# Token mixing in four row tiles, and a first head whose keys and first queries are float32 products

### What is the reference?

```python
W = weights[condition]                       # 16 conditions, 32x32 each
q = einsum('bct,bcd->bdt', x, W)             # mixes the 32 tokens of each sequence
qkv = q @ w_qkv.T                            # 32 query heads, 8 key/value heads of 128
scores = einsum('bskgd,btkd->bkgst', qh, kh) / sqrt(128)      # causal
attn = einsum('bkgst,btkd->bskgd', softmax(scores), vh)
x = x + attn @ w_dense.T
y = x @ W2.T + 0.5 * (x @ A[label]) @ B.T
x = x + y @ (scale * (qweight - zero_point)).T + bias
```

### What does the change do?

- A sequence's mixing matrix stays a 32x32 block (mixer) on its own 32 partitions. Each mixing product reads 32 rows, and four of them, with a PSUM bank each, stand side by side in the array. The pick adds up over four shifted one-hot products, 64 in place of 16. The rows of x are no longer permuted.
- ACT copies the mixed tokens unscaled to SBUF (C32). The first head's keys and first queries are one float32 product each of unscaled tokens and weights; what was scaling ahead of them is one factor at their eviction (evict_by).
- Mixed tokens are then scaled and split from C32; POOL makes the low part of the last tile and scales the first values' weights. The first values come after the first queries.
- The first key and value weights are loaded by two transfers. The bound "first" is of x alone; "kv0" is new. WARM_LONG goes from 4 to 8 fillers, and the eight of WARM_KEYS are gone. A few steps of heads 0 and 1 on DVE and ACT change places.

```diff
-    WARM, WARM_LONG, WARM_KEYS = 5, 4, 8
+    WARM, WARM_LONG = 5, 8
...
-        bd = sb("bd", [P, NT, TB, S])
+        pick = sb("pick", [P, B, 2 * S - RC])
+        mixer = sb("mixer", [P, NT, S])
...
+        C32 = ASEL[:, :, :, :].rearrange("p c b r -> p c (b r)")
...
-        EVENTS = {"first": (("x", "kv"), NT + 1), "q0": (("q",), 3), "kv1": (("kv",), 2), "q1": (("q",), 3), "d0": (("d",), 3)}
+        EVENTS = {"first": (("x",), NT), "kv0": (("kv",), 2), "q0": (("q",), 3), "kv1": (("kv",), 2), "q1": (("q",), 3), "d0": (("d",), 3)}
...
+        def eviction(i, t):
+
+            if i == 0 and t == KT:
+                return evict_by[:, 0:1]
+            if i == 0 and t == QT:
+                return evict_by[:, 1:2]
+            return EVICT
...
+            sp.dma_start(RQ[:, 0, 0, :], w_heads[0, 0, :, 0, :]).then_inc(s["k_in"], 16)
+            sp.dma_start(RQ[:, 0, 1, :], w_heads[0, 0, :, 1, :]).then_inc(rq_in[0][0], 16)
...
+            tail, scaled_tail = slice(TOK - P, TOK), APART[:, :, :].rearrange("p b r -> p (b r)").rearrange("p (c t) -> p c t", c=NC)
+            pool.wait_ge(s["c_full"], TB * NT // 2)
+            pool.wait_ge(s["scaled"], event_number("first") + 1)
+            pool.tensor_scalar(scaled_tail, C32[:, :, tail], scale["first", "x"], 1.0, ALU.mult, ALU.mult).then_inc(s["tail_scaled"], 1)
+            pool.wait_ge(s["tail_scaled"], 1)
+            pool.wait_ge(s["c_hi"], NT)
+            pool.tensor_tensor(CHL[:, 1, :, tail], scaled_tail, CHL[:, 0, :, tail], ALU.subtract).then_inc(s["tail_lo"], 1)
+            pool.wait_ge(s["v0_hi"], 1)
+            pool.tensor_scalar(RQ[:, 0, 1, :], RQ[:, 0, 1, :], scale["kv0", "kv"], 1.0, ALU.mult, ALU.mult).then_inc(s["v0_scaled"], 1)
             pool.wait_ge(s["v0_scaled"], 1)
...
+            def mixed_full(half):
+                tiles = slice(2 * half, 2 * half + 2)
+                act.wait_ge(s["c_done"], half + 1)
+                for j in range(TB):
+                    act.activation(C32.rearrange("p c (n j d) -> p n j c d", n=NT, j=TB)[:, tiles, j, :, :],
+                                   pC[half][j][:, 0:256].rearrange("p (n c d) -> p n c d", c=NC, d=S), ACT.Copy
+                                   ).then_inc(s["c_full"], 1)
+
             def mixed_high(n):
-                act.wait_ge(s["c_done"], n + 1)
-                if n == 0:
-                    act.wait_ge(s["scaled"], event_number("first") + 1)
-                act.activation(CHL[:, 0, :, n * P:(n + 1) * P], pC[n][:, :].rearrange("p (c d) -> p c d", c=NC),
-                               ACT.Copy, scale=scale["first", "x"]).then_inc(s["c_hi"], 1)
+                tile = slice(n * P, (n + 1) * P)
+                act.wait_ge(s["c_full"], TB * (n // 2 + 1))
+                act.activation(CHL[:, 0, :, tile], C32[:, :, tile], ACT.Copy, scale=scale["first", "x"]).then_inc(s["c_hi"], 1)
...
+            for half in range(NT // 2):
+                mixed_full(half)
+            act.wait_ge(s["scaled"], event_number("first") + 1)
             for n in range(NT):
                 mixed_high(n)
-            act.activation(WQ[0][:, 0, 1, :], RQ[:, 0, 1, :], ACT.Copy, scale=scale["first", "kv"])
-            act.activation(RQ[:, 0, 1, :], RQ[:, 0, 1, :], ACT.Copy, scale=scale["first", "kv"]).then_inc(s["v0_scaled"], 1)
             projected(0, KT)
+            act.wait_ge(s["scaled"], event_number("kv0") + 1)
+            act.activation(WQ[0][:, 0, 1, :], RQ[:, 0, 1, :], ACT.Copy, scale=scale["kv0", "kv"]).then_inc(s["v0_hi"], 1)
             act.wait_ge(s["scaled"], event_number("q0") + 1)
-            for t in range(2):
-                act.activation(WQ[0][:, 0, 2 + t, :], RQ[:, 0, 2 + t, :], ACT.Copy, scale=scale["q0", "q"]
-                               ).then_inc(s["first_hi"], 1)
+            act.activation(WQ[0][:, 0, 3, :], RQ[:, 0, 3, :], ACT.Copy, scale=scale["q0", "q"]).then_inc(s["q1_hi"], 1)
+            projected(0, QT)
+            split(2)
             projected(0, VT)
-            split(2)
-            projected(0, QT)
             split(2)
             projected(0, QT + 1)
             projected(0, QT + 2)
...
-                dve.scalar_tensor_tensor(CHL[:, 1, :, tile], pC[n][:, :].rearrange("p (c d) -> p c d", c=NC),
-                                         scale["first", "x"], CHL[:, 0, :, tile], ALU.mult, ALU.subtract
-                                         ).then_inc(s["c_lo"], 1)
+                dve.scalar_tensor_tensor(CHL[:, 1, :, tile], C32[:, :, tile], scale["first", "x"], CHL[:, 0, :, tile],
+                                         ALU.mult, ALU.subtract).then_inc(s["c_lo"], 1)
+
+            def evict_scale(n, e, g):
+
+                dve.tensor_scalar(evict_by[:, n:n + 1], scale[e, g], scale["first", "x"], EVICT, ALU.mult, ALU.mult
+                                  ).then_inc(s["evict_ready"], 1)
+                dve.wait_ge(s["evict_ready"], n + 1)
...
+            dve.tensor_tensor(pick[:, :, S - RC:S], hot_cond[:, :].unsqueeze(2).to_broadcast([P, B, RC]),
                               hot_row[:, :].unsqueeze(1).to_broadcast([P, B, RC]), ALU.mult).then_inc(s["pick_ready"], 1)
-            dve.tensor_tensor(diag[:, :], count[:, 0:TB], seq.to_broadcast([P, TB]), ALU.is_equal).then_inc(s["hot_ready"], 1)
-            dve.wait_ge(s["hot_ready"], 3)
             dve.wait_ge(s["picked"], 1)
             picked = pS[:, 0:NT * S].rearrange("p (n d) -> p n d", n=NT)
-            for n in range(NT):
-                dve.tensor_tensor(bd[:, n, :, :], picked[:, n, :].unsqueeze(1).to_broadcast([P, TB, S]),
-                                  diag[:, :].unsqueeze(2).to_broadcast([P, TB, S]), ALU.mult).then_inc(s["bd_ready"], 1)
+            dve.tensor_scalar(mixer[:, :, :], picked, 1.0, None, ALU.mult).then_inc(s["mixer_ready"], 1)
...
+            dve.wait_ge(s["k_in"], 16)
             pair_max(("w", 0, 0))
             scales("first")
-            dve.tensor_scalar(WQ[0][:, 0, 0, :], RQ[:, 0, 0, :], scale["first", "kv"], None, ALU.mult).then_inc(s["k0_hi"], 1)
-            dve.wait_ge(s["k0_hi"], 1)
-            low(WQ[0][:, 1, 0, :], RQ[:, 0, 0, :], WQ[0][:, 0, 0, :], "first_lo", scale["first", "kv"])
-            for n in range(NT):
-                mixed_low(n)
             pair_max(("w", 0, 1))
+            scales("kv0")
+            evict_scale(0, "kv0", "kv")
+            mixed_low(0)
+            mixed_low(1)
             pair_max(("w", 0, 2))
+            projected(0, KT)
+            scales("q0")
+            evict_scale(1, "q0", "q")
+            mixed_low(2)
+            dve.wait_ge(s["q1_hi"], 1)
+            low(WQ[0][:, 1, 3, :], RQ[:, 0, 3, :], WQ[0][:, 0, 3, :], "q1_lo", scale["q0", "q"])
+            projected(0, QT)
             invert("first")
             chained(dve.tensor_scalar(pxs[:, :], power["first", "x"], SHIFT ** 2 * EVICT ** -1 / WSCALE ** 2, None, ALU.mult))
-            scales("q0")
-            projected(0, KT)
-
-            def first_queries_low(t):
-                dve.wait_ge(s["first_hi"], 1 + t)
-                low(WQ[0][:, 1, 2 + t, :], RQ[:, 0, 2 + t, :], WQ[0][:, 0, 2 + t, :], "first_lo", scale["q0", "q"])
-
-            first_queries_low(0)
-            first_queries_low(1)
+            pair_max(("w", 1, 0))
             projected(0, VT)
-            pair_max(("w", 1, 0))
-            projected(0, QT)
             scales("kv1")
...
-                    last = mm(pS[q * S:(q + 1) * S, n * S:(n + 1) * S], pick[:, n * TB:(n + 1) * TB, :].rearrange("p j c -> p (j c)"),
-                              wcond[:, q * S:(q + 1) * S], start=True, stop=True)
+                    shift = S - RC - q * RC
+                    for j in range(TB):
+                        last = mm(pS[j * S:(j + 1) * S, n * S:(n + 1) * S], pick[:, n * TB + j, shift:shift + S],
+                                  wcond[:, q * S:(q + 1) * S], start=(q == 0), stop=(q == NQ - 1))
...
-            def mix(n):
-                pe.wait_ge(s["bd_ready"], n + 1)
-                pe.wait_ge(x_in[n // 2], 16)
-                for c in range(NC):
-                    last = mm(pC[n][:, c * P:(c + 1) * P], XN[:, n, c * P:(c + 1) * P],
-                              bd[:, n, :, :].rearrange("p j d -> p (j d)"), start=True, stop=True)
+            def mix(half):
+                pe.wait_ge(s["mixer_ready"], 1)
+                pe.wait_ge(s["hot_ready"], 3)
+                pe.wait_ge(x_in[half], 16)
+                for n in range(2 * half, 2 * half + 2):
+                    for c in range(NC):
+                        for j in range(TB):
+                            rows = slice(j * S, (j + 1) * S)
+                            last = mm(pC[half][j][:, (n % 2 * NC + c) * S:(n % 2 * NC + c + 1) * S], XN[rows, n, c * P:(c + 1) * P],
+                                      mixer[rows, n, :], start=True, stop=True)
                 last.then_inc(s["c_done"], 1)
 
-            maxima_at = {"first": 2, "q0": 4, "kv1": 5, "q1": 7, "d0": 9}
```

(140 more changed lines are left out.)

### What did one profiled run look like?

The page is one execution under the profiler, slowest core; times in us unless marked ns, Lnnn a source line. Parts: engine busy times, 40 slices in busy tenths (PEclk is TensorE's granted clock), DMA queues, the critical chain, the costliest instruction groups (busy, mean ns, idle before and its releaser), DMA issues.

```text
span 275.3 us, 5772 instructions; the slowest of 8 cores (271.0 to 275.3 us)
## 1 busy us (share of the span) xinstructions
PE 264.1 (96%) x2402; PEld 142.8 (52%) x2402; DVE 209.7 (76%) x359; ACT 156.7 (57%) x204; POOL 144.6 (53%) x104
## 2 busy tenths in 40 slices
PE   6888999998999999999999999999999999999994
PEld 2865443743444644564446444644464464444772
DVE  2587989899879787978797878798998968853422
ACT  2066567728854586457646764666386699831200
POOL 4011460407961985198619960997089867605500
PEclk9999999999999999999999999999999999999998
DMA  6998652232441622162225222002751000000005
GB/s 153 323 342 260 232 158 79 79 124 77 155 102 54 158 73 89 67 161 70 76 79 155 76 76 79 0 2 76 231 145 50 0 2 0 2 0 2 2 19 134
DMA packets 8521, 27.26 MB, mean 99 GB/s; under 512 B 1456, under 2 KB 1840, under 8 KB 8368
## 3 DMA queue, kind: packets, MB, share of 16 engines
q1 hardware_dynamic: 8352, 26.83, 31.9%
q10 hardware_dynamic: 144, 0.07, 0.1%
HBM read 25.85 MB, written 1.05 MB: 98 GB/s over the span
## 4 chain that ended last, share of the span: by engine, by line
PE 73%; DVE 12%; ACT 7%; DMA 2%; POOL 2%; issue 2%; DVEq 0%; SPq 0%; ACTq 0%
PE pP L924 27%; PE pD L1006 24%; PE pP L911 6%; PE pP L964 4%; DMA XN<-x_rows 2%; PE pA L1074 2%; ACT RQ L413 2%; DVE AHL L616 2%; PE pS L992 2%; DVE QHL L541 2%; ACT WQ L411 2%; POOL WQ L359 2%; PE pS L976 1%; PE pA L872 1%; PE pS L1074 1%
## 5 line engine op out<-in xcount | busy, mean ns | idle before, releaser
L924 PE MATMUL pP<-CHL,WQ 128*128 128x512 f16 x468 | 104.3, 379 | 2.5 <-DVE QHL L541 1.0
L359 POOL TENSOR_TENSOR WQ<-RQ,WQ 128x1024 f16<-128x1024 f32 (+1 forms) x27 | 56.3, 2097 | 61.8 <-ACT RQ L413 61.7
L1006 PE MATMUL pD<-AHL,WD 128*128 128x512 f16 x384 | 85.4, 379 | 0.0
L924 PEld LDWEIGHTS pP<-CHL,WQ 128*128 128x128 f16 x468 | 44.0, 98 | 55.6 <-issue 2.3
L1006 PEld LDWEIGHTS pD<-AHL,WD 128*128 128x128 f16 x384 | 36.4, 98 | 43.6 <-issue 0.4
L359 POOL TENSOR_TENSOR WD<-RD,WD 128x1024 f16<-128x1024 f32 x16 | 34.1, 2130 | 20.6 <-ACT RD L413 20.6
L535 DVE TENSOR_REDUCE BM<-RQ 128x1 bf16<-128x1024 f32 (+1 forms) x29 | 34.4, 1196 | 0.3
L411 ACT ACTIVATE WQ<-RQ,SC 128x1024 f16<-128x1024 f32 (+1 forms) x27 | 30.3, 1123 | 7.4 <-DVE SC L564 7.4
L541 DVE SCALAR_TENSOR_TENSOR QHL<-pP,QHL 128x512 f16<-128x512 f32 x32 | 22.1, 689 | 13.3 <-ACT QHL L431 13.0
L413 ACT ACTIVATE RQ<-RQ,SC 128x1024 f32<-128x1024 f32 (+1 forms) x27 | 30.2, 1119 | 0.0
L623 DVE SCALAR_TENSOR_TENSOR X<-pD,undo,X 128x512 f32<-128x512 f32 x32 | 23.5, 737 | 6.9 <-PE pD L1006 6.8
(11 more groups left out here) (128 smaller groups left out, 301.2 us busy)
## 6 DMA issues: line engine op xcount, KB each, us to landing
RQ<-w_heads SPq DMA_DIRECT2D x24, 512.0 KB, 4.3
RD<-w_dense SPq DMA_DIRECT2D x16, 512.0 KB, 3.8
XN<-x_rows SPq DMA_DIRECT2D x2, 512.0 KB, 7.2
X<-x_cols SPq DMA_DIRECT2D x1, 1024.0 KB, 17.5
RQ<-w_base SPq DMA_DIRECT2D x2, 512.0 KB, 7.4
RQ<-q_ffn SPq DMA_DIRECT2D x2, 512.0 KB, 4.0
out<-XN SPq DMA_DIRECT2D x3, 256.0 KB, 3.7
LA<-lora_a SPq DMA_DIRECT2D x1, 320.0 KB, 4.3
```

Of the source, the lines that this page charges most:

```text
L359: pool.tensor_tensor(part(pair, 1), raw(pair), part(pair, 0), ALU.subtract).then_inc(s["w_lo"], 1)
L924: last = mm(pP[number(i, t) % 2][:, :], head_piece(i, t, w, c), CHL[:, h, c, :], start=(c == 0 and w + h == 0), stop=(c == NC - 1 and w == 1))
L1006: last = mm(pD[c % 2][:, :], WD[i % 2][:, w, c, g * P:(g + 1) * P], AHL[:, h, g, :], start=(g == 0 and w + h == 0), stop=(g == G - 1 and w ...
```

### How long did it take before?

| | before |
|---|---|
| time, median of 2 runs | 277.56 us (277.31 to 277.81) |
| profiled execution, slowest core | 275.3 us span |
| PE busy | 264.1 us (96%) |
| DVE busy | 209.7 us (76%) |
| ACT busy | 156.7 us (57%) |
| POOL busy | 144.6 us (53%) |
| tokens x landed (first half) | 7.97 us |

### What was expected?

PE was taken to run nearly without a gap from the second queries, behind a latency chain. Mixing, keys, queries and values put that start at 24.2 for 26.40, 2.2 us earlier: 277.56 becomes 275.2 us, range 272.8 to 277.6.

### What happened to the run time?

Run time went up by 2.2%.

The changed kernel takes 282.4 us where the kernel before takes 276.5 (medians of runs on the same chips): the ratio is 1.0218, 95% interval 1.0187 to 1.0248. It is slower, by about 2%, where 275.2 was forecast. In some runs of several kernels here, and in every run of the last one, one die (four of the eight cores) or part of it ran at a lower clock from about 20 us on; such runs are left out of the times, and such dies out of the medians of spans.

What follows compares the result with a forecast made beforehand.

Steps and rivals of the forecast that it cites:

- Mixing in four row tiles takes 3.5 us, from 8.5 to 12.0: Opening: both halves of mixing, as row tiles side by side, estimated at 3.5 us, ending at 12.0.
- the sum: Opening chain added up: mixing to 12.0, keys to 15.6, queries to 19.2, values to 24.1, next queries at 24.2 us.
- Row tiles save time: Opening: the old mixing's 3.75 us and about 3 us for its halves go, replaced by 3.5 us for all.
- The second queries start at 24.2: First head: its second query product starts after the values at 24.2 us in place of 26.40, 2.2 us earlier.
- A float32 keys product takes about 3.6 us: First head: 32 float32 records for the keys take 3.6 us, against 2.84 us before; queries as much.
- PE idles about 2 us for POOL: Before the first values: PE waits about 2 us while POOL does the tail and scales and subtracts the values.
- Later splits keep up: After the opening: later splits do not delay PE, so the earlier start carries to the end, 277.56 to about 275.2 us.
- The way to slower: Opening: 64 small picks and eight cold fillers hold mixing until 10 us, POOL slips too: 278.5; slower by over 2% 0.02.

Runs made afterwards that it cites:

- the last one: The changed kernel with its row tiling alone undone (16 picks, block-diagonal mixing); median core span 273.4 us, no ratio of times could be had.

### Why was the prediction wrong?

The kernel became 2.2% slower (282.4 us against 276.5), where 275.2 us was forecast. The main cause is the row-tiled mixing with its 64 pick products. With that alone undone, and the float32 keys and queries, the scaling at eviction and the new order all kept, the median span of a core fell from 279.7 to 273.4 us, by 6.3 us; the kernel before has 272.6. The loss comes in two ways:

- **The instructions ran out.** A pick and a mixing product each became four small ones, so PE met the end of its instructions in hand inside mixing, at 9.7 us on the slowest core, where no wait stands in the program and 16 KB more were still to come. It stopped 2.2 to 3.4 us on every core, each time behind PE's 219th matmul record, and the clock fell to 0.50 in or just behind the stop, until 18.5 to 21.8 us. Taking 48 of the 64 picks away (which leaves parts of the mixing matrices at zero and the rest of the work as it is) removed the stop and 3.6 us of the median core span (279.7 to 276.1). Making the old kernel's picks 104 in place of 16 gave it a stop of 4.0 to 5.3 us, again behind the 219th record, the low clock on all cores, and 1.5% more time. With most weight transfers held back, PE still went on only 2.2 to 2.4 us after the 16 KB packet had started, so crowded queues are the smaller part of the wait.
- **Row-tiled mixing lost the clock by itself.** With 16 of the 64 picks and no stop the clock still fell on four of eight profiled cores, on one of them from 1.00 to 0.50 between 10 and 12 us with PE at work throughout. With row tiling undone it held through mixing on all eight. That is the other 2.7 us (276.1 to 273.4). How much belongs to each way depends on the order in which the two are removed, and why products of this shape lose the clock is not shown.

Point by point:

- *Mixing in four row tiles takes 3.5 us, from 8.5 to 12.0.* This is the step that failed. The rate, an estimate with no row behind it, was nearly right: 0.22 us for a group of four products, 1.8 us for the first half. But the sum took PE's instructions as always at hand and the clock as full once PE was warm. In the profile mixing ran from 7.30 to about 16.2 us, so that keys ended near 22.8 and not at 15.6.
- *Row tiles save time, since the old mixing took 3.75 and 3 us for its halves.* Those times came from the slowest core, where mixing ran at the low rate. At the full clock the block-diagonal mixing takes 3.8 us for all (7.74 to 11.55 on core 7 of the kernel before; 6.68 to 10.49 with row tiling undone) and row tiling, where nothing stops it, 3.8 as well (7.20 to 10.98): four 32-row products side by side go no faster than one of 128 rows. There was nothing to win.
- *The second queries start at 24.2, 2.2 us earlier than the 26.40 of the kernel before.* 26.40 was the latest of the eight cores; on the old kernel's quickest, with the clock up in time, they start at 22.66. The changed kernel with 16 picks starts them at 23.94 on a core that held the clock, close to the 24.2 forecast, and that is no gain against a warm core. Two small slips beside it: 277.56 less 2.2 is 275.4 and not 275.2, and 277.56 was the median of two runs, where ten give 276.5.
- *A float32 keys product takes about 3.6 us.* Right at the full clock: its halves took 1.99 and 1.97 us, and the queries began 3.7 us after the keys (10.90 to 14.60). At half the clock its first half alone took 3.78.
- *PE idles about 2 us for POOL.* The idle time was there, its reason not: POOL's scalings took 0.7 and 1.15 us, not up to 1.84, and PE waited for DVE's maxima instead, 1.33 us on the slowest core before the bound of the first queries and 0.97 before that of the second head's keys.
- *Later splits keep up.* They do, but on DVE a maximum of weights of 1.2 us was moved from ahead of a low part of the second head's queries to behind it, right before the softmax of head 0, and this puts the scores of head 1 1.1 us later. With the old order back, the scores of heads 0 and 1 stand 15.9 us apart again in place of 17.0.
- *The way to slower was seen in small part.* It counted the 64 picks as work that might hold mixing until 10 us, for 278.5. On the slowest core the picks took 1.56 us and mixing began at 7.30 (on the others up to 1.9, and 8.1 at the latest). Their number did the harm, not their time.

### What carries over to other kernels?

Count instructions as well as time: some two hundred tiny products at the very start can use up what PE has in hand. The sign here was a gap marked "issue" behind the same number of instructions on every core, with a packet of instructions starting 2 to 3 us before its end. Before crediting a faster opening, look at the same stretch on every core: here the old kernel's second queries started anywhere from 22.66 to 26.40 us, and the slowest core showed a cold clock, not the price of the work. Here row tiles of 32 rows saved nothing where the whole array does four sequences in one block-diagonal product (3.8 us either way), and they take four times the instructions.

### What did the runs show that was not expected?

- The stop stands at one and the same product on all eight cores, and lasts until 2.3 to 2.8 us after the 16 KB packet starts. In two different kernels it stands behind 219 matmul records. Holding most weight transfers back brought the packet to 8.9 to 9.7 us from 9.6 to 10.4 and the stop to 0.46 to 1.94 us; the time from packet to PE stayed at 2.2 to 2.4, on one core with no data moving.
- The granted clock fell from 2.4 to 1.2 GHz while PE was at work without a gap in products of 32 rows and 32 columns; with a full-array product ahead of each group of four it fell as well, on all eight cores.
- Each change between row tiles and the whole array cost about 0.12 us, an estimate: a group of four row-tiled products with one filler ahead took 0.57 us, a group alone 0.22, the filler about 0.11, and there are two changes.
